# Which engine copies the transposed probabilities out of PSUM: a table by phase, or a fixed rule of even and odd units

## The chip, the cores and the metric

The kernel runs on one core of a Trainium2 chip. The core has a matrix engine (TensorE, PE in the rows), a vector engine (VectorE, DVE), an engine for activation functions (ScalarE, ACT), a general one (GpSimd, POOL) and queues for transfers (DMA). They run side by side and meet only at semaphores. The metric is the device time of one execution in microseconds, lower is better; several executions are timed and the median is given. One further execution is profiled, and all rows come from it.

## What is computed

Four images of 128 channels and 16 x 16 places go through a convolutional attention block, a squeeze and expand block, a sliding window attention with 8 heads, a quantized linear layer, a causal attention with 8 heads and a mixture of 8 experts of which each token uses 2. The two attentions with heads are the part that matters here. Cut down:

```
t = to_tokens(x)                                   # (4, 256, 128)
t = t + window_attention(ln(t), Wq, Wk, Wv, Wo)    # 8 heads, window of 64
t = t + quantized_linear(ln(t), weight, bias)
t = t + causal_attention(ln(t), W_K, W_Q, W_V, W_O)
t = t + experts(ln(t), W_router, W1, b1, W2, b2)   # softmax gates of the best 2 of 8

# each of the two attentions, per image and head:
scores = q @ k.T / sqrt(16), masked
attn   = softmax(scores)
out    = attn @ v
```

## The kernel before

Each of the five engines runs one straight program, written out by hand; there is no scheduler. What stands earlier on an engine runs earlier, whether it is urgent or not, and semaphores alone order the engines among each other.

The four images are worked in pairs, `PAIRS = ((0, 1), (2, 3))`. The two attentions with heads make four phases: phase 0 is the window attention of images 0 and 1, phase 1 that of images 2 and 3, phase 2 the causal attention of images 0 and 1, phase 3 that of images 2 and 3. In the trace phase 1 lies at about 75 to 104 us, phase 2 at 104 to 133 and phase 3 at 133 to 163. Two images of a pair take turns; the first is called n0 and the second n1.

A phase has six units per image. A unit is one PSUM bank of scores, 128 queries by 512 (2 heads with 256 keys, or 4 with 128). Its way through the engines is:

- TensorE makes the scores (L702, L708) in bank `lane[n][u % 2]`;
- VectorE takes the negated maxima (`largest`, L1096);
- ScalarE takes the exponentials with their sums (`exps`, L483), 2 or 4 instructions a unit;
- TensorE turns the probabilities (`turn_probs`, L726) into one single bank, `lane[n][2]`;
- ScalarE (`probs_turned`, L492 and L493, in the rows under L450, a helper's line) or VectorE (L1155) copies that bank into `probT[n]` in SBUF and raises `pT_ready[n]`;
- TensorE multiplies by the values (`mix`, L742), one unit later.

The table `VECTOR_TURNS` (L249) says which units' copy VectorE makes: 0, 2 and 4 in phase 0, only 4 in phases 1 and 2, and 2 and 4 in phase 3. ScalarE makes the others.

Phases 1 to 3 carry work of the other pair beside their own (`ASIDE`). At step 1 VectorE adds the output of the attention before (`add_attention`, L1183, which raises `t_ready`) and then takes the statistics of the normalization that follows (`norm_variance`, L1048 to L1057). GpSimd raises them to the power -1/2 (`power`, L348). At step 2 VectorE applies the result (`norm`, L1062), TensorE turns the normalized tokens (`turn`, L651) and ScalarE copies them to `hT`. At steps 3 and 4 TensorE multiplies them (`product`, L662, in phase 3 L665). In phases 1 and 2 VectorE then adds the bias and quantizes (L1144 and L1190 to L1192, tiles `fy` and `fz`), and GpSimd adds the quantized result to the tokens (L354 to L358). TensorE's next transposes wait for L1144 (`ffn_copied`), since they share its bank.

TensorE's own program has the transposes of tokens between the scores of n1 and the transposes of n1's probabilities. Its first transposes of a phase wait for `t_ready`, since the attention output stood in the same bank.

Of the kernel before, what the change touches and what calls it, by code (L numbers as in the profile page):

```python
# [52 lines left out]
def build(nc, x, packed, w1, w2, routes, out):  # L53
    with ExitStack() as ctx:
# [184 lines left out]
        PHASES = [(a, ns) for a in range(2) for ns in PAIRS]  # L239
# [4 lines left out]
        ASIDE = (None, 1, 1, 3)  # L244
# [1 line left out]

        STATS_STEP, NORM_STEP, TURN_STEP, PRODUCT_STEP, NEXT_STEP = 1, 2, 3, 4, 4

        VECTOR_TURNS = ((0, 2, 4), (4,), (4,), (2, 4))  # L249

        ROUTE_STEP = 4

        LAST_NORM, LAST_ROUTES = 2, 6
# [13 lines left out]
        def other(n):  # L267

            return (n + 2) % B
# [19 lines left out]
        def tiles(ap):  # L289
            return ap.rearrange("q (i c) -> q i c", i=TT)  # L290
# [150 lines left out]
        def _(act):  # L441
# [7 lines left out]
            def copy(dst, src, scale=1.0):  # L449
                return nc.scalar.activation(dst, src, ACT.Copy, scale=scale)  # L450

            def turned(j, n):
                act.wait_ge(lnT_full, normed(j, n))
                if j == 3:
                    copy(xhi[:, n * T:(n + 1) * T], norm_bank(j, n)[:, 0:T])
                if j == 3:
                    copy(acc[:, n * T:(n + 1) * T], norm_bank(j, n)[:, T:2 * T])
                copy(hT[n][:, :], norm_bank(j, n)[:, 0:T]).then_inc(lnT_ready, 1)

            def queries_keys(a, n):  # L460

                act.wait_ge(aqk_full, 2 * (a * B + n) + 1)
                copy(k_parts[n % 2][:, :, :], lane[n][1][:, :].rearrange("r (g t) -> r g t", g=2)
                     ).then_inc(k_hi_ready, 1)
                act.wait_ge(aqk_full, 2 * (a * B + n) + 2)
                copy(q_hi[n % 2][:, :, :], lane[n][0][:, :].rearrange("r (g t) -> r g t", g=2), float(HD) ** -0.5
                     ).then_inc(q_hi_ready, 1)

            def masked_keys(a, n):

                act.wait_ge(k_parts_ready, a * B + n + 1)
                for h in range(HG):
                    last = copy(kM[n % 2][:, h, :], k_parts[n % 2][:, 0, :].bitcast(F32), const("headmask", h, h + 1))
                last.then_inc(kM_act_ready, 1)

            def exps(a, n, u):
                act.wait_ge(max_ready[n], a * UNITS + u + 1)
                if u >= 2:

                    act.wait_ge(pT_full[n], a * UNITS + u - 1)  # L480
                width = unit_width(u)
                for i, h in enumerate(unit_heads(n, u)):
                    last = nc.scalar.activation(  # L483
                        prob[n][:, u % 2, i * width:(i + 1) * width],
                        lane[n][u % 2][:, i * width:(i + 1) * width], ACT.Exp,
                        bias=negmax[n][:, unit_query(u), h:h + 1], accum_out=sums[n][:, unit_query(u), h:h + 1])
                last.then_inc(exp_done[n], 1)

            def probs_turned(a, n, u):
                if u in VECTOR_TURNS[a * 2 + n // 2]:  # L490
                    return
                act.wait_ge(pT_full[n], a * UNITS + u + 1)  # L492
                copy(probT[n][:, u % 2, :], lane[n][2][:, :]).then_inc(pT_ready[n], 1)  # L493

            def exp_of_gap(h):
                act.wait_ge(gap_ready, h + 1)
                of = slice(h * NT // 2, (h + 1) * NT // 2)
                nc.scalar.activation(gap[:, of], gap[:, of], ACT.Exp).then_inc(exp_gap, 1)

            def units(a, ns, aside, a_before):  # L500
                for u in range(UNITS + 1):
                    if u == ROUTE_STEP + 1 and aside == 3:
                        exp_of_gap(0)
                    for n in ns:
                        if aside and (u, n) in ((TURN_STEP - 1, ns[1]), (TURN_STEP, ns[0])):

                            turned(aside, other(n ^ 1))
                        if u >= 1 and not (u == 1 and a_before is not None):
                            probs_turned(a, n, u - 1)
                        if u < UNITS:  # L510
                            exps(a, n, u)
                    if u == 1 and a_before is not None:
                        for n in ns:
                            probs_turned(a, n, 0)

            def inverse_sums_turned(a, n):
                act.wait_ge(rT_full, a * B + n + 1)
                copy(rT[n % 2][:, :], lane[n][2][:, :]).then_inc(rT_ready, 1)
# [69 lines left out]
            for p, (a, ns) in enumerate(PHASES):  # L588
                if p >= 2:
                    for n in ns:  # L590
                        turned(2, n)
                for n in ns:
                    queries_keys(a, n)
                masked_keys(a, ns[1])
                if p == 0:
                    for n in PAIRS[1]:
                        turned(0, n)
                if p:
                    for n in ns:
                        inverse_sums_turned(PHASES[p - 1][0], other(n))  # L600
                units(a, ns, ASIDE[p], PHASES[p - 1][0] if p else None)
            def turn_routes(h):
                act.wait_ge(combT_full, h + 1)
                copy(combT[:, h * 512:(h + 1) * 512], r_bank[h][0:E, :]).then_inc(combT_ready, 1)
# [396 lines left out]
        def _(dve):  # L1001
# [91 lines left out]
            def largest(a, n, u):  # L1093
                dve.wait_ge(s_full[n], a * UNITS + u + 1)
                heads = unit_heads(n, u)
                V.tensor_reduce(negmax[n][:, unit_query(u), heads[0]:heads[-1] + 1],  # L1096
                                lane[n][u % 2][:, :].rearrange("q (h k) -> q h k", h=len(heads)),
                                AX.X, ALU.max, negate=True).then_inc(max_ready[n], 1)
# [33 lines left out]
            def units(a, ns, aside, a_before):  # L1132
                before = [other(n) for n in ns]
                for u in range(UNITS + 1):
                    if u == 1 and a_before is not None:
                        for n in ns:
                            largest(a, n, u)
                        for n in before:
                            add_attention(a_before, n)
                    for n in ns:  # L1140
                        if u == PRODUCT_STEP and aside == 1:

                            dve.wait_ge(ffn_full, other(n) + 1)
                            V.tensor_tensor(fy[n % 2][:, :, :], tiles(lane[n][2][:, T:2 * T]), tiles(const("fb")),  # L1144
                                            ALU.add).then_inc(ffn_copied, 1)
                            quantize(other(n))
                        if u == PRODUCT_STEP and aside == 3:
                            logits(other(n))
                        if 0 < u < UNITS and not (u == 1 and a_before is not None):
                            largest(a, n, u)  # L1150
                        if u == NORM_STEP and aside:
                            norm(aside, other(n))
                        if u - 1 in VECTOR_TURNS[a * 2 + ns[0] // 2]:
                            dve.wait_ge(pT_full[n], a * UNITS + u)
                            V.tensor_copy(probT[n][:, (u - 1) % 2, :], lane[n][2][:, :]).then_inc(pT_ready[n], 1)  # L1155
                    if u == ROUTE_STEP and aside == 3:
                        best_experts(0)
                    if u == ROUTE_STEP + 1 and aside == 3:
                        gates(0)
                    if u == STATS_STEP and aside:  # L1160
                        norm_variance(before)
                    if u >= NEXT_STEP and u - NEXT_STEP < 2 and aside == 1:
                        m = before[u - NEXT_STEP]
                        dve.wait_ge(x3_ready, m + 1)
                        norm_variance([m])
                    if u == NEXT_STEP + 1 and aside == 1:
                        norm(2, before[0])
# [13 lines left out]
            def add_attention(a, n):  # L1181
                dve.wait_ge(wo_full, a * B + n + 1)
                V.tensor_tensor(t[n][:, :, :], tiles(lane[n][2][:, 0:T]), t[n][:, :, :], ALU.add).then_inc(t_ready, 1)  # L1183
                dve.wait_ge(t_ready, a * B + n + 1)
# [294 lines left out]
```

## Time and profile before

| | us |
|---|---|
| median of 3 executions | 261.81 |
| lowest, highest | 261.81, 262.35 |
| the profiled execution | 262.35 |
| its span in the profile | 260.6 |
| TensorE busy | 241.5 (93%) |
| VectorE busy | 205.5 (79%) |
| ScalarE busy | 175.3 (67%) |
| GpSimd busy | 83.6 (32%) |

The span is the time between the first and the last instruction that the profile shows; 1.75 us of the execution's time lie outside of it. A share of busy time is an average over stages that have different limits, so it doesn't tell which engine sets the pace at a given place. In the timelines an instruction's idle time before it and what ended that idle time stand in brackets. Neighbouring rows of one engine may overlap a little, as the next instruction starts while the last one still drains: VectorE's start 0.60 us apart where each lasts 0.68.

### The profile page before, as it was taken

To read this page: it belongs to the slowest core of one execution; us is meant where nothing else is said; L and a number is where in the kernel's file an instruction comes from. 1 tells how busy PE (TensorE), PEld (TensorE's weight loads), DVE (VectorE), ACT (ScalarE), POOL (GpSimd) and SP (SyncE) were. 2 spreads that over 40 slices of the span, in tenths; PEclk is the share of its full clock that TensorE was granted. 3 is DMA by queue.
4 is the path that set the end of the run, shared out by engine and by line. 5 is a ranking of instruction groups with operands and counts; after the bars stand their busy time and mean duration, and the time that the engine had idled before them with its cause. 6 is when DMAs were issued, how large, how long until landed. Compare 5 with 4: busy or idle time off the path is not lost.

```text
span 260.6 us, 4634 instructions
## 1 busy us (share of the span) xinstructions
PE 241.5 (93%) x1545; PEld 179.1 (69%) x1547; DVE 205.5 (79%) x532; ACT 175.3 (67%) x500; POOL 83.6 (32%) x151
## 2 busy tenths in 40 slices
PE   7999879789998999989899898998999999999994
PEld 2787556556765666667576666786788788888882
DVE  3775759976699697987989677579599889599985
ACT  2276344599678976799777986953865395677750
POOL 5200113988898773966540310002200000000000
PEclk9999999999999999999999999999999999999999
DMA  6900000003531320000000000401111000621101
GB/s 196 347 20 3 0 1 0 0 3 87 153 86 27 77 65 0 0 3 0 1 3 1 3 0 3 163 17 28 40 42 43 0 0 20 192 75 40 42 0 40
DMA packets 9318, 11.84 MB, mean 45 GB/s; under 512 B 704, under 2 KB 5952, under 8 KB 9168
## 3 DMA queue, kind: packets, MB, share of 16 engines
q1 hardware_dynamic: 8864, 11.23, 14.1%
q10 hardware_dynamic: 432, 0.33, 0.4%
q8 instruction: 12, 0.20, 0.3%
q14 instruction: 10, 0.08, 0.1%
HBM read 11.00 MB, written 0.56 MB: 44 GB/s over the span
## 4 chain that ended last, share of the span: by engine, by line
PE 52%; DVE 29%; ACT 12%; issue 4%; DMA 1%; POOL 1%; DVEq 0%; SPq 0%; ACTq 0%
DVE negmax L1096 6%; ACT prob L483 5%; PE bank L726 4%; PE bank L674 4%; PE bank L702 4%; PE bank L975 4%; PE bank L972 4%; PE bank L973 4%; PE bank L960 4%; PE bank L962 4%; PE bank L961 4%; PE bank L742 3%; DVE hlo L1350 2%; DVE kM L1084 2%; ACT hb L615 2%
## 5 line engine op out<-in xcount | busy, mean ns | idle before, releaser
L483 ACT ACTIVATE prob<-bank,negmax 128x256 f32<-128x256 f32 (+1 forms) x128 | 52.6, 434 | 8.5 <-DVE negmax L1096 8.3
L615 ACT ACTIVATE hb<-bank,pk 128x512 f32<-128x512 f32 x64 | 42.7, 709 | 17.9 <-PE bank L962 17.9
L1350 DVE TENSOR_TENSOR hlo<-hb,hhi 128x512 fp32r<-128x512 f32 x64 | 42.7, 689 | 12.0 <-ACT hhi L618 10.9
L1096 DVE TENSOR_REDUCE negmax<-bank 128x2 f32<-128x512 f32 (+1 forms) x48 | 32.6, 686 | 12.4 <-PE bank L708 12.3
L726 PE MATMUL bank<-pk,prob 128*128 128x128 f32 x192 | 29.5, 278 | 6.0 <-ACT prob L483 3.3
L726 PEld LDWEIGHTS bank<-pk,prob 128*128 128x128 f32 x192 | 21.8, 142 | 10.9 <-ACT prob L483 5.8
L483 ACT ACTIVATION_READ_ACCUMULATOR prob<-bank,negmax 128x1 f32 x128 | 28.1, 220 | 0.0
L348 POOL TENSOR_TENSOR rstd<-ve,neghalf 128x2 f32<-128x2 f32 x16 | 11.5, 728 | 50.8 <-DVE ve L1057 50.8
L960 PE MATMUL bank<-xhi,w_hi 128*128 128x512 f32 x64 | 25.4, 397 | 0.2
L972 PE MATMUL bank<-hhi,w_hi 128*128 128x512 f32 x64 | 25.3, 395 | 0.0
L450 ACT ACTIVATE probT<-bank 128x512 f32<-128x512 f32 x38 | 22.7, 613 | 3.6 <-PE bank L726 3.3
L975 PE MATMUL bank<-hlo,w_hi 128*128 128x512 f32 x64 | 24.9, 390 | 0.0
L962 PE MATMUL bank<-xhi,w_lo 128*128 128x512 f32 x64 | 24.9, 390 | 0.0
L961 PE MATMUL bank<-xlo,w_hi 128*128 128x512 f32 x64 | 24.9, 389 | 0.0
L973 PE MATMUL bank<-hhi,w_lo 128*128 128x512 f32 x64 | 24.9, 389 | 0.0
L702 PE MATMUL bank<-kM,q_hi 128*128 128x512 f32 x48 | 23.5, 490 | 1.3 <-DVE kM L1084 1.3
L390 POOL TENSOR_TENSOR w_lo<-w_raw,w_hi 128x256 fp32r<-128x256 f32 x32 | 23.4, 732 | 2.6
L618 ACT ACTIVATE hhi<-bank,pk 128x512 fp32r<-128x512 f32 x32 | 22.6, 706 | 0.0
L702 PE MATMUL bank<-kM,q_lo 128*128 128x512 f32 x48 | 18.9, 395 | 0.0
L371 POOL TENSOR_SCALAR kM<-k_parts,pk 128x256 fp32r<-128x256 f32 x32 | 15.2, 495 | 7.1 <-DVE k_parts L1070 7.0
L708 PE MATMUL bank<-pk 128*128 128x512 bf16 (+1 forms) x48 | 17.0, 355 | 0.0
L742 PE MATMUL bank<-probT,vh 128*32 128x128 f32 x384 | 15.5, 279 | 0.2 <-ACT probT L450 0.2
(149 smaller groups left out, 487.6 us busy)
## 6 DMA issues: line engine op xcount, KB each, us to landing
w_raw<-w SPq DMA_DIRECT2D x16, 256.0 KB, 3.1
comb_b<-routes SPq DMA_DIRECT2D x16, 256.0 KB, 3.4
pk<-packed SPq DMA_DIRECT2D x1, 1408.0 KB, 9.3
pk<-packed SPq DMA_DIRECT2D x1, 560.0 KB, 6.0
xs<-x SPq DMA_DIRECT2D x3, 128.0 KB, 3.0
out<-acc SPq DMA_DIRECT2D x3, 128.0 KB, 1.7
xs<-x ACTq DMA_DIRECT2D x1, 128.0 KB, 3.2
out<-acc ACTq DMA_DIRECT2D x1, 128.0 KB, 1.8
```

The costliest lines, as they stand in the source:

```text
L483: last = nc.scalar.activation(prob[n][:, u % 2, i * width:(i + 1) * width], lane[n][u % 2][:, i * width:(i + 1) * width], ACT.Exp, bias=ne ...
L615: nc.scalar.activation(hb[blk % 2][:, j, :], h_bank[j][:, :], ACT.Relu, bias=bias).then_inc(h_ready, 1)
L702: mm(dst[:, :], part[n % 2][:, g, i * 128:(i + 1) * 128], kM[n % 2][:, heads[0]:heads[-1] + 1, 0:width], start=(part is q_hi), stop=False, ...
L726: last = nc.tensor.transpose(lane[n][2][:, i * 128:(i + 1) * 128], prob[n][:, u % 2, i * 128:(i + 1) * 128], ident)
L960: mm(h_bank[j][:, :], w_hi[e][:, 0, chunk], xhi[:, cols], start=True, stop=False)
L961: mm(h_bank[j][:, :], w_hi[e][:, 0, chunk], xlo[:, cols], start=False, stop=False)
L962: mm(h_bank[j][:, :], w_lo[e][:, 0, chunk], xhi[:, cols], start=False, stop=True).then_inc(h_full, 1)
L972: mm(y_bank[blk % 2][:, :], w_hi[e][:, 1, chunk], hhi[blk % 2][:, j, :], start=(j == 0), stop=False)
L973: mm(y_bank[blk % 2][:, :], w_lo[e][:, 1, chunk], hhi[blk % 2][:, j, :], start=False, stop=False)
L975: last = mm(y_bank[blk % 2][:, :], w_hi[e][:, 1, chunk], hlo[blk % 2][:, j, :], start=False, stop=(j == HC - 1))
L1096: V.tensor_reduce(negmax[n][:, unit_query(u), heads[0]:heads[-1] + 1], lane[n][u % 2][:, :].rearrange("q (h k) -> q h k", h=len(heads)), A ...
L1350: V.tensor_tensor(hlo[blk % 2][:, j, :], hb[blk % 2][:, j, :], hhi[blk % 2][:, j, :].bitcast(F32), ALU.subtract).then_inc(hlo_ready, 1)
```

## The change

The table is gone. In all four phases VectorE copies the transposed probabilities of units 0, 2 and 4, and ScalarE those of 1, 3 and 5. Phase 0 had that split already. Units 0 and 2 go from ScalarE to VectorE in phases 1 and 2, unit 0 in phase 3. With two images each that is 10 copies of 48; VectorE has 24 after it and had 14.

```diff
-        VECTOR_TURNS = ((0, 2, 4), (4,), (4,), (2, 4))
...
             def probs_turned(a, n, u):
-                if u in VECTOR_TURNS[a * 2 + n // 2]:
-                    return
                 act.wait_ge(pT_full[n], a * UNITS + u + 1)
                 copy(probT[n][:, u % 2, :], lane[n][2][:, :]).then_inc(pT_ready[n], 1)
...
-            def units(a, ns, aside, a_before):
+            def units(a, ns, aside):
...
-                        if u >= 1 and not (u == 1 and a_before is not None):
+                        if u >= 1 and (u - 1) % 2 == 1:
                             probs_turned(a, n, u - 1)
                         if u < UNITS:
                             exps(a, n, u)
-                    if u == 1 and a_before is not None:
-                        for n in ns:
-                            probs_turned(a, n, 0)
...
-                units(a, ns, ASIDE[p], PHASES[p - 1][0] if p else None)
+                units(a, ns, ASIDE[p])
...
                         if u == NORM_STEP and aside:
                             norm(aside, other(n))
-                        if u - 1 in VECTOR_TURNS[a * 2 + ns[0] // 2]:
+                        if u >= 1 and (u - 1) % 2 == 0:
                             dve.wait_ge(pT_full[n], a * UNITS + u)
                             V.tensor_copy(probT[n][:, (u - 1) % 2, :], lane[n][2][:, :]).then_inc(pT_ready[n], 1)
```

On VectorE, in step 1 of phase 1 (the same in phases 2 and 3), this stood in a row before: the attention outputs of images 0 and 1 are added, then come the statistics for the next normalization (`stats`, `mv`, `ve`), the maxima of unit 2 (`negmax2`) and the normalization itself (`ht0`).

```order
L1183 TENSOR_TENSOR t0<-bank2,t0 128x256
L1183 TENSOR_TENSOR t1<-bank6,t1 128x256
L1048 BN_STATS stats0<-t0 128x6 x2
...
L1057 TENSOR_SCALAR ve1<-mv1 128x2
L1096 TENSOR_REDUCE negmax2<-bank0 128x2
L1062 TENSOR_SCALAR ht0<-t0,mv0,rstd0 128x128 x2
L1096 TENSOR_REDUCE negmax3<-bank4 128x2
L1062 TENSOR_SCALAR ht1<-t1,mv1,rstd1 128x128 x2
L1096 TENSOR_REDUCE negmax2<-bank1 128x4
L1096 TENSOR_REDUCE negmax3<-bank5 128x4
L1144 TENSOR_TENSOR fy0<-bank2,pk 128x256
```

And this stands there now:

```order
L1176 TENSOR_TENSOR t0<-bank2,t0 128x256
L1176 TENSOR_TENSOR t1<-bank6,t1 128x256
L1148 COPY probT2<-bank2 128x512
L1148 COPY probT3<-bank6 128x512
L1041 BN_STATS stats0<-t0 128x6 x2
...
L1055 TENSOR_SCALAR ht1<-t1,mv1,rstd1 128x128 x2
L1089 TENSOR_REDUCE negmax2<-bank1 128x4
L1148 COPY probT2<-bank2 128x512
L1089 TENSOR_REDUCE negmax3<-bank5 128x4
L1148 COPY probT3<-bank6 128x512
L1137 TENSOR_TENSOR fy0<-bank2,pk 128x256
```

The two copies of unit 0 stand between the added tokens and their statistics; those of unit 2 stand one behind each image's maxima of unit 3, ahead of the bias and the quantization (`fy0`). In phase 3 the second pair of copies was there before.

On ScalarE, from step 1 to step 3 of phase 2, this stood in a row before (`prob` are the exponentials, `hT2` and `hT3` the turned tokens of the other pair):

```order
L483 ACTIVATE prob1,sums1<-bank5,negmax1 128x128 x4
L450 ACTIVATE probT0<-bank2 128x512
L450 ACTIVATE probT1<-bank6 128x512
L450 ACTIVATE probT0<-bank2 128x512
L483 ACTIVATE prob0,sums0<-bank0,negmax0 128x256 x2
L450 ACTIVATE hT2<-bank2 128x256
L450 ACTIVATE probT1<-bank6 128x512
L483 ACTIVATE prob1,sums1<-bank4,negmax1 128x256 x2
L450 ACTIVATE hT3<-bank6 128x256
L450 ACTIVATE probT0<-bank2 128x512
L483 ACTIVATE prob0,sums0<-bank1,negmax0 128x128 x4
L450 ACTIVATE probT1<-bank6 128x512
```

And now:

```order
L481 ACTIVATE prob1,sums1<-bank5,negmax1 128x128 x4
L448 ACTIVATE probT0<-bank2 128x512
L481 ACTIVATE prob0,sums0<-bank0,negmax0 128x256 x2
L448 ACTIVATE hT2<-bank2 128x256
L448 ACTIVATE probT1<-bank6 128x512
L481 ACTIVATE prob1,sums1<-bank4,negmax1 128x256 x2
L448 ACTIVATE hT3<-bank6 128x256
L481 ACTIVATE prob0,sums0<-bank1,negmax0 128x128 x4
```

Two copies are gone from behind the exponentials of unit 1 and one from each image ahead of the exponentials of unit 3; nothing else moved. TensorE and GpSimd run the same instructions in the same order as before.

## Rows read from the trace of the kernel before

**Rows 1.** The page: shares of the span in the chain that ended last.

```profile
PE 52%; DVE 29%; ACT 12%; issue 4%; DMA 1%; POOL 1%; DVEq 0%; SPq 0%; ACTq 0%
```

**Rows 2.** Busy us (and instructions) of each engine in phases 1, 2 and 3.

```profile
75.00:104.00 29.00, 26.91 (x224) 18.62 (x227) 24.14 (x65) 23.18 (x85) 20.22 (x36) 1.00 0.20 56
104.00:133.00 29.00, 26.51 (x237) 18.75 (x230) 24.94 (x67) 23.84 (x86) 18.61 (x32) 1.00 0.01 1
133.00:163.00 30.00, 27.92 (x263) 19.91 (x262) 23.60 (x72) 24.31 (x89) 6.65 (x12) 1.00 0.01 1
```

**Rows 3.** Instructions writing probT: ns min/median/max, first and last start, forms.

```profile
L450 ACT ACTIVATE probT<-bank x38: 592/602/673, 20.2 to 160.2; 128x512 f32<-128x512 f32 x38
...
L1155 DVE COPY probT<-bank x14: 674/681/692, 53.8 to 158.3; 128x512 f32<-128x512 f32 x14
```

**Rows 4.** Timeline of TensorE, phase 2: start, us, line, count, [idle <-releaser].

```profile
111.72 1.14 PE L726 MATMUL bank<-pk,prob 128*128 128x128 f32 x8 [0.17 <-DVE t L1183]
...
114.21 0.63 PE L726 MATMUL bank<-pk,prob 128*128 128x128 f32 x4 [0.76 <-ACT probT L450]
...
115.53 0.44 PE L651 MATMUL bank<-pk,ht 128*128 128x128 f32 x2
...
117.93 0.60 PE L726 MATMUL bank<-pk,prob 128*128 128x128 f32 x4
```

**Rows 5.** Timeline of VectorE, phase 2.

```profile
112.12 0.87 DVE L1048 BATCH_NORM_STATS2 stats<-t 128x6 f32<-128x128 f32 x4
...
114.23 0.61 DVE L1062 TENSOR_SCALAR ht<-t,mv,rstd 128x128 f32<-128x128 f32 x2
...
119.97 0.42 DVE L1144 TENSOR_TENSOR fy<-bank,pk 128x256 f32<-128x256 f32 x1
...
121.77 0.69 DVE L1096 TENSOR_REDUCE negmax<-bank 128x2 f32<-128x512 f32 x1 [0.39 <-PE bank L708]
...
123.25 0.77 DVE L1191 TENSOR_SCALAR fz<-fz 128x256 f32<-128x256 f32 x1
124.05 0.29 DVE L1192 TENSOR_SCALAR fz<-fz 128x256 f32<-128x256 f32 x1
```

**Rows 6.** Timeline of GpSimd, phase 2 and, last row, phase 3.

```profile
113.49 1.38 POOL L348 TENSOR_TENSOR rstd<-ve,neghalf 128x2 f32<-128x2 f32 x2 [1.95 <-DVE ve L1057]
...
123.14 0.73 POOL L358 TENSOR_TENSOR t<-t,fz 128x256 f32<-128x256 f32 x1
...
144.25 1.38 POOL L348 TENSOR_TENSOR rstd<-ve,neghalf 128x2 f32<-128x2 f32 x2 [6.88 <-DVE ve L1057]
```

**Rows 7.** Timeline of TensorE, phase 3.

```profile
146.35 0.33 PE L651 MATMUL bank<-pk,ht 128*128 128x128 f32 x1
...
149.18 0.60 PE L726 MATMUL bank<-pk,prob 128*128 128x128 f32 x4
```

**Rows 8.** Timeline of VectorE, phase 3.

```profile
142.94 0.87 DVE L1048 BATCH_NORM_STATS2 stats<-t 128x6 f32<-128x128 f32 x4
...
149.82 0.69 DVE L1155 COPY probT<-bank 128x512 f32<-128x512 f32 x1 [0.18 <-PE bank L726]
...
151.71 0.69 DVE L1155 COPY probT<-bank 128x512 f32<-128x512 f32 x1 [0.50 <-PE bank L726]
152.32 0.17 DVE L1197 COPY lg<-bank 128x16 f32<-128x16 f32 x1
```

**Rows 9.** Timeline of VectorE, phase 1.

```profile
81.33 0.87 DVE L1048 BATCH_NORM_STATS2 stats<-t 128x6 f32<-128x128 f32 x4
...
89.17 0.42 DVE L1144 TENSOR_TENSOR fy<-bank,pk 128x256 f32<-128x256 f32 x1
...
91.08 0.69 DVE L1096 TENSOR_REDUCE negmax<-bank 128x2 f32<-128x512 f32 x1 [0.49 <-PE bank L708]
```

**Rows 10.** Timeline of TensorE, phase 1.

```profile
84.74 0.44 PE L651 MATMUL bank<-pk,ht 128*128 128x128 f32 x2
...
87.14 0.60 PE L726 MATMUL bank<-pk,prob 128*128 128x128 f32 x4
```

## The prediction

> **What bounds the kernel now.** I read the chain of waits first: TensorE holds 52% of it, but VectorE 29% and ScalarE only 12% [rows 1]. So moving work from ScalarE to VectorE takes from the engine that holds less of the chain. The windows of the three phases concerned show both engines with room on average: VectorE is busy 24.1, 24.9 and 23.6 us, ScalarE 23.2, 23.8 and 24.3 [rows 2]. By sums, then, the work is already balanced in phase 1 and VectorE is ahead in phase 2. The sums do not decide it; the timelines do. In each phase they show three stretches. At step 1 TensorE waits for ScalarE: 0.76 us in phase 2 until the copies of unit 0 are done [rows 4]. In steps 2 and 3 TensorE works nearly without a gap. From step 4 on, in phases 1 and 2, VectorE is the pace: it last waits for TensorE ahead of n0's maxima of unit 4, 0.49 and 0.39 us [rows 5, 9], and from there to the end of the phase it waits for nothing but one power on GpSimd.
>
> **Step 1: the copies of unit 0, phases 1 to 3.** A copy lasts 0.60 us on ScalarE and 0.68 on VectorE [rows 3], where the next instruction starts 0.60 after it. On VectorE the two now stand ahead of the statistics, and they can't start when the tokens are added, because the transposes that they read start only at that point. In phase 2 these start at 111.72, eight of them; four take about 0.63 [rows 4], so the first copy starts at about 112.39 (0.04 from one engine to the next, as from 149.18 + 0.60 to 149.82 [rows 7, 8]), the second at 112.99, and the statistics at 113.60 in place of 112.12 [rows 5]. That is a delay of 1.48, of which 1.2 is work and the rest waiting.
>
> Behind the statistics are the power, the normalization, TensorE's transposes of tokens, and then everything on TensorE. The power starts at 113.49 + 1.48 = 114.97, its first half is done 0.74 later (114.23 - 113.49, where the normalization starts [rows 5, 6]) at 115.71, the normalization lasts 0.61, and TensorE's transposes of tokens can start at 116.37. They start at 115.53 now [rows 4], set by ScalarE's later copies and not by this path. So the delay that gets through is 0.84; the other 0.64 is what ScalarE's relief gives back: the 0.76 wait is gone, and a new one stands behind it. Phase 3 by the same sum: 144.25 + 1.48 + 0.74 + 0.61 + 0.05 = 147.13 against 146.35, 0.78 [rows 6, 7]. Phase 1: the statistics move from 81.33 to 82.81; with the 1.37 from statistics to power of phase 2, and the same rest, 85.58 against 84.74, 0.84 [rows 9, 10]. TensorE has no gap in the step after this, so nothing wins it back. In phase 3 that is all: **+0.78**.
>
> **Step 3: the copies of unit 2, phases 1 and 2.** Phase 3 has them on VectorE already and shows their price. There TensorE turns n0's probabilities of unit 2 at 149.18, and VectorE is through with both copies at 152.32 [rows 7, 8], 3.14 later, as the second copy waits 0.50 for transposes that come behind TensorE's product for the tokens. In phase 2 TensorE's row is at 117.93 + 0.84 = 118.77, so VectorE is free for the bias and the quantization at 121.91 in place of 119.97 [rows 4, 5]: 1.94 later. It had 0.39 us of idle time ahead of the maxima of unit 4, which goes. What is left is 1.55, and VectorE's row has no gap to take it up. Phase 1: 87.14 + 0.84 + 3.14 = 91.12 against 89.17, less 0.49, which is 1.46 [rows 9, 10]. ScalarE saves two copies there, but it then waits for the maxima, and TensorE's transposes wait for `ffn_copied`, which is late by the same.
>
> **The quantization against GpSimd.** GpSimd starts to add the first image's quantized result when VectorE hands it over. Its last of three operations runs from 123.14 to 123.87, and VectorE's second step on the second image takes 0.77 beside it, where the step behind it takes 0.29 with GpSimd done [rows 5, 6]. After the change GpSimd's operations start 1.94 later and VectorE's 1.55, so relative to VectorE they lie 0.39 later and meet one more of its three steps. That costs another 0.77 - 0.29 = 0.48; I take 0.45 each in phases 1 and 2, and nothing as the other bound. The Trainium skill has this as a lock, not a sharing (page SBUF — State Buffer, section Who interferes with whom): a VectorE operation that uses two ports and a GpSimd operation can't run at once, and the one that comes second waits to the end of the first. The trace agrees: 123.25 + 0.77 is 0.15 behind the end of GpSimd's row. By a sharing instead the total overlap would be the same as now and the term zero.
>
> **The sum.** 1.46 + 1.55 + 0.78 + 0.90 = 4.69. All other instructions of the program are the same and in the same order, phase 0 included, and no transfer is due in these phases that a delay of 5 us would meet; the expert stage starts late by the sum of the delays and has the same work. The profiled execution took 262.35, so 267.0 for it; the median of the three is 0.54 lower, so **266.5**.
>
> **Bounds.** From below: suppose that only the delay of the normalization gets through in every phase and unit 2 costs nothing beyond it; 0.84 + 0.84 + 0.78 = 2.5, or 264.3. From above: suppose VectorE's idle time takes up nothing; 10 copies at 0.60, and the wait of 0.28 ahead of the first copies three times, is 6.8, or 268.6. The lock's two ends lie inside.
>
> **Rivals.**
> A, the gain. TensorE waited 0.76 us for ScalarE in phase 2 [rows 4], and phases 1 and 3 have the same order. If the statistics had slack, so that the normalization never held TensorE, three such waits would go: 262.35 - 2.3, or 259.5 as a median. ScalarE's row for it: two more copies leave ahead of the exponentials of unit 3. Against it: in the trace the normalization's path has only 0.64 us of slack to 1.48 of delay. It decides at the point where the power, the normalization and the transposes of tokens come later than ScalarE's copies did. I give it 0.08. The Trainium skill would lead one to this rival (page TensorEngine Tiling (Array Packing), section PSUM Bottleneck): both ScalarE and VectorE should empty PSUM. Both do before and after; an even split in count isn't an even split of load.
> B, VectorE as the bound everywhere: every copy costs its full 0.60 and more meetings with GpSimd come on top, 268.6 or above. For it: 24.1 and 24.9 of 29 us busy before 2.4 us are added [rows 2]. Against it: the idle times of 0.39 and 0.49 and the slack of 0.64 are real. 0.11.
> C, no difference: a delay at step 1 is taken up by the wait of ScalarE that goes, and the one at step 3 by VectorE's idle time, 261.8. It needs TensorE's transposes of tokens to start no later than at 115.53. 0.06.
>
> **How the numbers follow.** The forecast has 0.72, B 0.11, A 0.08, C 0.06; 0.03 is for what I don't see. Faster by over 0.2% (which is about what a measurement of this kernel can tell from no change) 0.09, within it 0.06, slower 0.85. The range from 264.1 to 268.7 holds the forecast with both ends of its unknown costs and the near part of B.
>
> **What would show it.** Each step has its row. VectorE's copies of unit 0 start some 0.65 us behind TensorE's first transposes of a phase, and the statistics start 1.4 to 1.5 us later after `t` is added than before. TensorE's idle time ahead of the transposes of unit 1 is gone, and one of about 1.5 us or more ended by `ht` stands ahead of L644's (now) transposes of tokens. The distance from the projections of one phase to those of the next grows by about 1.9 in phases 1 and 2 and by 0.8 in phase 3, with nothing before or behind. L1191's counterpart has a second slow step at its side. The forecast is wrong if the statistics turn out not to be what TensorE waits for next, or if VectorE has idle time left between the bias of the second image and the end of phase 1 or 2.

## The result, and the profile after

| | before | after |
|---|---|---|
| median, us | 261.81 | 270.0 |
| lowest and highest of 4 | 261.78, 262.35 | 268.59, 271.11 |
| profiled execution, us | 262.35 | 268.04 |
| its span, us | 260.6 | 266.2 |
| mean granted clock of TensorE | 1.00 | 0.994 |

The changed kernel is slower by a ratio of 1.029 (95% interval 1.024 to 1.035). The forecast was 266.5 in a range up to 268.7; the direction was right, the time lies outside. Two things stand out. The times are spread over 2.5 us where those of before lie within 0.6, and the granted clock is below 1. The two belong together, as 20 executions of the changed kernel with their clocks show:

```
mean granted clock      executions   us
0.994                   4            267.98 to 268.30
0.990 and 0.991         5            268.14 to 268.75
0.987                   5            269.14 to 270.63
0.978 and 0.981         6            270.80 to 271.37
```

Their median is 269.2, so the four executions behind the 270.0 lie on the long side. None has 1.00. The kernel before had 0.992 to 1.00, and 261.39 to 262.97 us, in 47 further executions. Two executions count in no comparison of this document, as they lie far above all others of their kernel: one of the changed kernel, at 274.95 us with a clock of 0.969, and one of the run with the statistics first, at 280.67 us with 0.852.

The page of the changed kernel shows the chain of waits, the counterpart of [rows 1], and the granted clock in 40 slices:

```profile
PEclk9999999999999999999999889999999999999999
...
PE 46%; DVE 36%; ACT 8%; issue 4%; DMA 2%; POOL 2%; SPq 0%; DVEq 0%; ACTq 0%
```

VectorE holds 36% of the chain in place of 29%, TensorE 46 in place of 52 and ScalarE 8 in place of 12. Two slices, at about 146 to 160 us, show a lower clock. The windows of the three phases, with their ends where they lie now, answer to [rows 2] (span, then busy us of TensorE, its weight loads, VectorE, ScalarE, GpSimd, then the granted clock):

```profile
75.00:106.00 31.00, 27.24 (x232) 18.80 (x231) 27.05 (x70) 21.72 (x81) 20.45 (x36) 1.00 0.17 49
106.00:138.00 32.00, 27.46 (x234) 19.45 (x236) 28.13 (x71) 22.77 (x84) 18.97 (x33) 1.00 0.01 2
138.00:168.00 30.00, 26.85 (x250) 19.06 (x243) 23.18 (x72) 21.99 (x85) 5.42 (x10) 0.94 0.00 1
```

In this execution the clock fell in phase 3 alone. VectorE's timeline in phase 2 answers to [rows 5]:

```profile
112.32 0.93 DVE L1176 TENSOR_TENSOR t<-bank,t 128x256 f32<-128x256 f32 x2
113.62 1.29 DVE L1148 COPY probT<-bank 128x512 f32<-128x512 f32 x2 [0.36 <-PE bank L719]
114.82 0.86 DVE L1041 BATCH_NORM_STATS2 stats<-t 128x6 f32<-128x128 f32 x4
...
122.60 0.69 DVE L1148 COPY probT<-bank 128x512 f32<-128x512 f32 x1 [0.54 <-PE bank L719]
123.21 0.41 DVE L1137 TENSOR_TENSOR fy<-bank,pk 128x256 f32<-128x256 f32 x1
...
125.57 0.87 DVE L1183 TENSOR_SCALAR fz<-fy 128x256 f32<-128x256 f32 x1
126.47 0.78 DVE L1184 TENSOR_SCALAR fz<-fz 128x256 f32<-128x256 f32 x1
127.29 0.29 DVE L1185 TENSOR_SCALAR fz<-fz 128x256 f32<-128x256 f32 x1
```

The two copies of unit 0 stand between the added tokens and the statistics and wait 0.36 for the transposes; n1's copy of unit 2 waits 0.54 and stands ahead of the bias. Two of three steps on the second image are slow now, 0.87 and 0.78, where one of 0.77 and one of 0.39 were. In the kernel before, the first of the three was

```profile
122.82 0.39 DVE L1190 TENSOR_SCALAR fz<-fy 128x256 f32<-128x256 f32 x1
```

TensorE's timeline answers to [rows 10, 4 and 7]; these are rows of phase 1 (the first) and phase 2:

```profile
84.96 0.41 PE L644 MATMUL bank<-pk,ht 128*128 128x128 f32 x2 [1.82 <-DVE ht L1055]
...
112.88 1.14 PE L719 MATMUL bank<-pk,prob 128*128 128x128 f32 x8 [0.17 <-DVE t L1176]
...
114.46 0.63 PE L719 MATMUL bank<-pk,prob 128*128 128x128 f32 x4
...
117.66 0.41 PE L644 MATMUL bank<-pk,ht 128*128 128x128 f32 x2 [1.99 <-DVE ht L1055]
```

And these are phase 3's, where the clock falls:

```profile
145.76 1.14 PE L719 MATMUL bank<-pk,prob 128*128 128x128 f32 x8 [0.16 <-DVE t L1176]
...
150.47 0.30 PE L644 MATMUL bank<-pk,ht 128*128 128x128 f32 x1 [1.93 <-DVE ht L1055]
...
152.40 0.79 PE L695 MATMUL bank<-kM,q_hi 128*128 128x512 f32 x1
152.99 0.63 PE L695 MATMUL bank<-kM,q_lo 128*128 128x512 f32 x1
```

The wait of 0.76 for ScalarE is gone, and one of 1.82, 1.99 or 1.93 us for the normalized tokens has come. In phase 3 the score matmuls behind it take 0.79 and 0.63 where they take 0.47 and 0.40 at other places. The windows of 2 us give the clock there:

```profile
148.00:150.00 2.00, 0.54 (x3) 0.10 (x1) 1.91 (x12) 0.92 (x2) 1.01 (x2) 1.00 0.00 0
150.00:152.00 2.00, 1.53 (x20) 1.39 (x24) 1.44 (x5) 1.55 (x8) 0.36 (x1) 0.90 0.03 8
152.00:154.00 2.00, 2.00 (x16) 0.91 (x7) 0.00 (x0) 1.47 (x6) 0.73 (x1) 0.50 0.00 0
154.00:156.00 2.00, 2.00 (x12) 1.60 (x10) 1.19 (x2) 1.04 (x4) 0.03 (x1) 0.74 0.00 0
```

TensorE was busy 0.54 of 2 us, and shortly behind that it ran at half speed, 1.2 GHz of 2.4.

**Where the time went, phase by phase.** The start of `add_attention` marks each phase: 80.37, 111.16 and 141.98 before, 79.60, 112.32 and 145.19 after. The transposes of the routes (L939, now L932) at 161.47 and 167.16 end phase 3. The distances are 30.79, 30.82 and 19.49 before, 32.72, 32.87 and 21.97 after: +1.93, +2.05 and +2.48. What lies ahead of phase 1 is 0.77 shorter in this execution and what lies behind 0.1 shorter, which leaves the 5.6 us between the spans.

### The profile page after: what moved, and what is told of

The parts are those of the page before. It is cut to its first block, busy times and chain, and to the rows that moved or that the text cites. A ratio compares the mean times of both kernels' runs of the same rounds, so it can differ in the third digit from the quotient of the medians.

```text
span 266.2 us, 4637 instructions
## 1 busy us (share of the span) xinstructions
PE 241.4 (91%) x1545; PEld 179.3 (67%) x1547; DVE 212.0 (80%) x542; ACT 171.7 (64%) x490; POOL 83.7 (31%) x151
## 4 chain that ended last, share of the span: by engine, by line
PE 46%; DVE 36%; ACT 8%; issue 4%; DMA 2%; POOL 2%; SPq 0%; DVEq 0%; ACTq 0%
DVE negmax L1089 7%; PE bank L667 4%; DVE probT L1148 4%; PE bank L968 4%; PE bank L966 4%; PE bank L965 4%; PE bank L953 4%; PE bank L719 4%; PE bank L955 4%; PE bank L954 3%; PE bank L695 3%; ACT prob L481 3%; DVE hlo L1343 2%; DMA pk<-packed 2%; PE bank L735 2%
## 5 line engine op out<-in xcount | busy, mean ns | idle before, releaser
L448 ACT ACTIVATE probT<-bank 128x512 f32<-128x512 f32 x28 | 16.9, 606 | 5.9 <-PE bank L719 5.6
L1148 DVE COPY probT<-bank 128x512 f32<-128x512 f32 x24 | 16.2, 684 | 3.7 <-PE bank L719 3.7
```

## The experiments

All times are medians of several executions; the kernel before, run on the same chip beside each group, had 261.6 to 261.8. "The distances" are the three just defined, from each run's own trace.

**TensorE's gap filled.** The changed kernel, with idle matmuls where TensorE waits for the normalized tokens:

```diff
                             pe.wait_ge(pT_ready[n ^ 1], a * UNITS + at - 1)
+                            if job is turn and n == ns[1]:
+                                keep_clock(lane[n ^ 1][2], 7)
                             job(aside, other(n ^ 1))
```

> The changed kernel, with seven matmuls of 512 columns on unused data put on TensorE in each of phases 1 to 3, in the gap ahead of the first transposes of tokens that wait for the normalization (their bank is free there and is written over). Theory 1: the changed kernel's time over 266.5 us and its spread (268.6 to 271.1) come from TensorE's granted clock, which falls to half behind the new gap of 1.8 to 1.9 us, in one phase of some executions and in two or three of others. The gap is filled, so the clock stays at full speed (1.00) in every execution, the time is 266.4 to 266.8 and the spread goes below 0.7 us. Rival (the spread comes from transfers or from GpSimd meeting VectorE at other places): 270 us with the same spread, or somewhat more, as TensorE has more to do.

Measured: 266.91 us (266.09 to 267.36, ratio 1.019, interval 1.017 to 1.021), clock 1.00 in four executions and 0.998 in one. The windows of phase 3, at the same places:

```profile
148.00:150.00 2.00, 1.68 (x9) 0.71 (x9) 1.91 (x12) 0.90 (x2) 0.99 (x2) 1.00 0.03 8
150.00:152.00 2.00, 1.95 (x26) 1.23 (x24) 1.46 (x5) 1.61 (x8) 0.39 (x1) 1.00 0.00 0
152.00:154.00 2.00, 2.00 (x17) 1.52 (x13) 0.81 (x2) 1.98 (x9) 0.74 (x1) 1.00 0.00 0
```

More work on TensorE made the kernel 3.1 us faster (2.3 against the median of the 20 executions) and halved its spread (1.3 us in place of 2.5; I had expected below 0.7). Its distances are 32.65, 32.81 and 20.31: +1.86, +1.99 and +0.82 over before. The first two hardly differ from those of the changed kernel, whose clock had held in those phases; the third lost 1.66 us, which was the clock. The rival falls.

**Unit 0 alone**, on the kernel before:

```diff
-        VECTOR_TURNS = ((0, 2, 4), (4,), (4,), (2, 4))
+        VECTOR_TURNS = ((0, 2, 4), (0, 4), (0, 4), (0, 2, 4))
```

> The kernel before, with only the copies of unit 0 moved to VectorE in phases 1 to 3 (six copies). Theory 1: each phase gets the delay of the normalization, 0.9 to 1.0 us as the trace after shows, 2.8 in all, and behind each gap of 1.8 us the granted clock may fall, at 1.5 us each time: 264.6 without a fall, 266.1 with one, 267.6 with two, so a median near 267 and a spread as wide as that of the changed kernel. Rival (the load of VectorE, 10 copies at 0.6 to 0.8 us each, sets the time): 6 copies are 60% of the 8.2 us, 266.7, without a spread by the clock.

Measured: 266.21 us (265.98 to 267.24; 1.017, interval 1.015 to 1.020), clock 0.994 in the profiled execution. Its distances are 31.78, 33.35 and 20.37: +0.99, +2.53, +0.88. The clock fell in phase 2, behind a gap of 1.99 us, and that phase alone is long. One window shows the clock at 0.50:

```profile
118.00:120.00 2.00, 2.00 (x19) 1.08 (x12) 0.58 (x2) 1.41 (x5) 1.71 (x5) 0.50 0.00 0
```

Four of the five executions have 0.994, and the longest, 267.24, has 0.984. The median is that of one fall (266.1), below the 267 that I took for the likeliest, and the spread of 1.3 us is narrower than I expected. The rival's 266.7 is only 0.5 off, so the median decides little; the distances do, as a load without the clock would not lengthen one phase by 1.5 us more than the two others.

**Unit 2 alone:**

```diff
-        VECTOR_TURNS = ((0, 2, 4), (4,), (4,), (2, 4))
+        VECTOR_TURNS = ((0, 2, 4), (2, 4), (2, 4), (2, 4))
```

> The kernel before, with only the copies of unit 2 moved to VectorE, in phases 1 and 2 (four copies). Theory 1: nothing of the normalization is delayed, so there is no new gap on TensorE and the clock stays at 1.00 in every execution. VectorE comes to the quantization 1.1 us later, less 0.4 to 0.5 us of idle time, in each phase, and GpSimd's additions meet one more of its steps: 0.6 to 1.1 us a phase, 263.1 to 264.0. Rival (load of VectorE): 4 of 10 copies, 40% of 8.2 us, 265.1. Second rival (unit 2's copies cost nothing alone, as their delay only counts behind that of unit 0): 261.8.

Measured: 263.51 us (263.38 to 264.53; 1.007, interval 1.005 to 1.009), clock 0.999. The distances are 31.74, 31.76 and 19.48: +0.95, +0.94, 0. Both rivals fall. VectorE's timeline in phase 2 shows the mechanism alone, the wait of n1's copy ahead of the bias and two slow steps:

```profile
120.66 0.69 DVE L1155 COPY probT<-bank 128x512 f32<-128x512 f32 x1 [0.55 <-PE bank L726]
121.26 0.41 DVE L1144 TENSOR_TENSOR fy<-bank,pk 128x256 f32<-128x256 f32 x1
...
123.95 0.70 DVE L1191 TENSOR_SCALAR fz<-fz 128x256 f32<-128x256 f32 x1
124.69 0.77 DVE L1192 TENSOR_SCALAR fz<-fz 128x256 f32<-128x256 f32 x1
```

**Unit 0 alone, gap filled** (both edits above):

> Only unit 0 moved, as in the run of that name, and TensorE's gap filled with seven matmuls as in the first run. Theory 1: the clock stays at 1.00, and what is left is the delay of the normalization alone, 3 times 0.9 to 1.0: 264.5 to 264.9 with a spread below 0.7. Rival (no effect of the clock): the same time as the kernel with unit 0 moved and no filling.

Measured: 264.6 us (264.02 to 267.18; 1.013, interval 1.009 to 1.016), clock 1.00 in the profiled execution. Its distances are 31.69, 31.69 and 20.32: +0.90, +0.87, +0.83. Unit 0 without the clock costs 2.60 and unit 2 costs 1.89 by the distances; the filled changed kernel has 4.67, so the two add up within 0.2. Two executions lie beyond the spread that I expected. The one at 265.65 has a clock of 0.994, as after a fall, so the filling did not keep the clock every time. The one at 267.18 has 1.00, and what it had is open, as it was not profiled.

**Unit 0 of phase 3 alone**, two copies:

```diff
-        VECTOR_TURNS = ((0, 2, 4), (4,), (4,), (2, 4))
+        VECTOR_TURNS = ((0, 2, 4), (4,), (4,), (0, 2, 4))
```

> The kernel before, with only the copies of unit 0 of phase 3 moved to VectorE (two copies). Theory 1: one delay of 0.9 to 1.0 us, and one gap of 1.9 us on TensorE, behind which the granted clock falls in some executions: near 262.7 where it stays, near 264.2 where it falls, and nothing above 264.8. Rival (a copy costs VectorE 0.6 and TensorE's clock is not concerned): 263.0 with no second level.

Measured: 263.82 us (262.60 to 264.34; 1.007, interval 1.005 to 1.009). The six executions fall into two groups by their clocks: 264.06, 264.27 and 264.34 with 0.993 to 0.994, and 262.60, 263.01 and 263.59 with 0.997 to 1.00. The upper group is as expected, the lower one is spread wider. The profiled one, 264.34, has the fall, in the one phase that has the gap:

```profile
144.00:146.00 2.00, 0.96 (x7) 0.49 (x5) 2.00 (x12) 0.64 (x2) 0.59 (x1) 1.00 0.04 8
146.00:148.00 2.00, 1.11 (x8) 1.11 (x8) 1.76 (x6) 1.47 (x6) 0.78 (x2) 0.85 0.00 0
148.00:150.00 2.00, 2.00 (x20) 1.10 (x18) 0.00 (x0) 1.92 (x7) 0.73 (x1) 0.50 0.00 0
150.00:152.00 2.00, 2.00 (x13) 1.33 (x11) 0.82 (x2) 0.57 (x3) 0.00 (x0) 0.80 0.00 0
```

Its third distance is 21.91, against 20.32 with the gap filled: one fall costs 1.59 us. Two copies of 0.68 us cost up to 2.4.

**Statistics ahead of the copies of unit 0**, in the changed kernel:

```diff
                         for n in before:
                             add_attention(a_before, n)
+                    if u == STATS_STEP and aside:
+                        norm_variance(before)
...
-                    if u == STATS_STEP and aside:
-                        norm_variance(before)
```

> The changed kernel, with the statistics of the next normalization back ahead of VectorE's copies of unit 0 in phases 1 to 3. Theory 1 (place in VectorE's program, not the number of copies, delays the normalization): the statistics start right behind the added tokens again, at the old distance of 0.96 us. The normalization itself still stands behind the copies, so TensorE's transposes of tokens come about 0.6 us later than in the kernel before instead of 0.9 to 1.0, and its idle time is split into two gaps of 0.6 to 1.1 us, behind which the clock should stay at 1.00. With unit 2's cost of 2.2 as it was: 265.3 to 266.2, with a spread below 0.8. Rival (the load decides): as the changed kernel with its gap filled, 266.9, and a fallen clock in some executions, so near 270.

Measured: 266.86 us without the execution at 280.67, and 267.4 with it (1.021, interval 1.018 to 1.024), clock 1.00 in the profiled execution. In phase 2 TensorE shows the two gaps:

```profile
114.15 1.14 PE L719 MATMUL bank<-pk,prob 128*128 128x128 f32 x8 [0.17 <-DVE t L1176]
...
116.65 0.63 PE L719 MATMUL bank<-pk,prob 128*128 128x128 f32 x4 [0.76 <-DVE probT L1150]
...
118.76 0.41 PE L644 MATMUL bank<-pk,ht 128*128 128x128 f32 x2 [0.89 <-DVE ht L1055]
```

A miss in size. In phase 2 it is 4.61 us from the first transposes to L644, against 3.81 before and 4.78 after, so the place of the statistics is worth 0.17 there and not 0.3: GpSimd now works on weights beside the normalization, which takes 1.00 for its first image in place of 0.60. The distances are 32.81, 32.54 and 19.85, against 32.65, 32.81 and 20.31 of the filled kernel: 0.16 more, 0.27 less and 0.46 less, 0.57 less in all. So the place of the statistics matters, but by less than I expected and not alike in the phases. With two short gaps in place of the long one the clock was 1.00 in three executions and 0.992 in two, at 267.94 and 267.95: it did not hold every time.

**TensorE's transposes of tokens later**, in the changed kernel and in the one before. On TensorE:

```diff
+                            if job is turn and n == ns[1]:
+                                continue
...
                 if u >= 2:
                     mix(a, ns, u - 2)
+                if aside and u == TURN_STEP - 1:
+                    pe.wait_ge(pT_ready[ns[0]], a * UNITS + TURN_STEP - 1)
+                    turn(aside, other(ns[0]))
```

And on ScalarE:

```diff
-                        if aside and (u, n) in ((TURN_STEP - 1, ns[1]), (TURN_STEP, ns[0])):
+                        if aside and (u, n) == (TURN_STEP, ns[0]):
                             turned(aside, other(n ^ 1))
...
                         if u < UNITS:
                             exps(a, n, u)
+                        if aside and (u, n) == (TURN_STEP - 1, ns[1]):
+                            turned(aside, other(n ^ 1))
```

> The changed kernel, with TensorE's first transposes of tokens moved behind the transposes of n1's probabilities of unit 1 and the products of unit 0, and ScalarE's copies of those tokens moved behind the exponentials of n1's unit 2. Theory 1: the gap of 1.8 to 1.9 us on TensorE holds 1.0 us of work that was ready, so it shrinks to about 0.9, the clock stays at 1.00, and the delay of 0.9 to 1.0 a phase is gone: what is left is unit 2's cost, 263.5 to 264.5. Rival (VectorE is the bound all through phases 1 and 2, whatever TensorE does): the delay stays, 266.5 to 267.

> The kernel before with the same move of TensorE's transposes of tokens. Theory 1: there they were not what TensorE waited for, ScalarE's copies were, so little changes: 261.3 to 262.2. Rival (the order of TensorE costs in the kernel before too): 259 to 260.5.

Measured: 265.86 us (1.016, interval 1.013 to 1.018) in the changed kernel, 262.96 (1.004, interval 1.002 to 1.006) in the one before. In the changed kernel the clock is 0.997 to 1.00 in five executions (0.991 in the sixth, at 267.0), but only a part of the delay goes: the distances are 32.33, 32.51 and 20.17, 0.76 less in all than those of the filled kernel. The trace of phase 2 shows the next thing in line, at once:

```profile
117.87 0.41 PE L646 MATMUL bank<-pk,ht 128*128 128x128 f32 x2 [0.98 <-DVE ht L1061]
...
119.59 0.41 PE L646 MATMUL bank<-pk,ht 128*128 128x128 f32 x2 [0.62 <-DVE ht L1061]
```

The second image's transposes wait another 0.62 for its own normalization. Both expectations were too low, by 1.4 and 0.8 us: I had followed one wait and not the one behind it. In the kernel before, the transposes of unit 2 then wait 0.29 for ScalarE's `hT`.

**One image's copy of unit 2**, in the kernel before (n0's alone, in phases 1 and 2, goes to VectorE; ScalarE's test has the same addition):

```diff
+        VECTOR_TOO = ((1, 2, 0), (2, 2, 0))
...
-                        if u - 1 in VECTOR_TURNS[a * 2 + ns[0] // 2]:
+                        if u - 1 in VECTOR_TURNS[a * 2 + ns[0] // 2] or (a * 2 + n // 2, u - 1, n % 2) in VECTOR_TOO:
```

> The kernel before, with only n0's copy of unit 2 moved to VectorE in phases 1 and 2 (two copies). It falls into idle time of 0.66 us that VectorE has ahead of n1's maxima of unit 3, and VectorE doesn't wait for n1's transposes. Theory 1: the cost of unit 2 comes from the second image's copy, which waits behind TensorE's product and stands ahead of the quantization; so this one is free, or gains what ScalarE saves: 261.0 to 262.0. Rival (each copy costs VectorE's 0.6): 262.9.

Measured: 261.97 us (1.001, interval 0.9995 to 1.0025): no difference. Its distances are 30.90, 30.91 and 19.50, so n0's copy costs at most 0.1 a phase. By subtraction the rest of unit 2's 0.94 us a phase belongs to n1's copy; that one was not moved alone.

**The opposite direction:** unit 4 of phases 1 and 2 to ScalarE.

```diff
-        VECTOR_TURNS = ((0, 2, 4), (4,), (4,), (2, 4))
+        VECTOR_TURNS = ((0, 2, 4), (), (), (2, 4))
```

> The kernel before, with the copies of unit 4 in phases 1 and 2 given to ScalarE (four copies, the opposite direction to the change). Theory 1: from the quantization to the end of phases 1 and 2 VectorE is the pace and ScalarE waits 0.18 to 0.63 us for it three times, so taking 1.2 us a phase from VectorE helps until ScalarE is the pace, at about 0.3 us a phase less: 260.8 to 261.8. Rival (the old table was best at each entry): 262.5 or more.

Measured: 262.16 us (1.003, interval 1.002 to 1.004). Slightly slower, between my expectation and the rival. No kernel of this study beats the one before with the whole computation.

**GpSimd's part in the quantization**, with and without the change. In both kernels the first two of GpSimd's three operations are left out:

```diff
                 y, z = fy[n % 2], fz[n % 2]
-                G.tensor_tensor(z[:, :, :], z[:, :, :], y[:, :, :], ALU.subtract).then_inc(ffn_step, 1)
-                pool.wait_ge(ffn_step, 2 * n + 1)
-                G.tensor_tensor(z[:, :, :], z[:, :, :], y[:, :, :], ALU.add).then_inc(ffn_step, 1)
-                pool.wait_ge(ffn_step, 2 * n + 2)
```

> The changed kernel with its gap filled (266.9), with two of GpSimd's three operations on each quantized image left out (the subtraction and the addition that only round). Theory 1: with one operation left GpSimd is done ahead of VectorE's three steps on the second image, which then last 0.29 each in place of 0.29, 0.70 and 0.77 (phase 1) and 0.87, 0.78 and 0.29 (phase 2): 1.9 us less, 265.0. To be read beside the kernel before with the same left out. Rival (the meeting of GpSimd and VectorE costs the same before and after the change): the distance of the two stays at the 5.1 us that the pair has with all three operations.

> The kernel before with two of GpSimd's three operations on each quantized image left out, as in the run above. Theory 1: of VectorE's steps on the second image only those of 0.77 and 0.39 go back to 0.29, 1.0 us in phases 1 and 2 together, so 260.8, and the distance to the filled kernel above is 4.2 in place of 5.1: the difference is what the change added in meetings. Rival: 261.8, as VectorE's time there is not on the path; then the term was none.

Measured: 264.11 us and 260.45 us, 0.9 and 0.35 below what I expected. The medians are 3.7 apart in place of 5.2, a difference of 1.5 where I had 0.9. The distances are cleaner, as they hold only phases 1 and 2: leaving it out saves 1.03 and 1.21 in the filled kernel, 0.50 and 0.74 in the kernel before. So the change added 0.53 and 0.47, 1.00 in all. The durations of VectorE's steps on the second image say nearly the same: beyond 0.29 each they add up to 0.47 and 0.58 us a phase in the kernel before and 0.89 and 1.06 in the filled one, 0.90 more in all. The rest of the 1.5 is not in the distances: with GpSimd's operations left out, medians and distances are both 3.7 apart, and with all of them the medians are 5.2 apart and the distances 4.67. The runs don't place that 0.5. With GpSimd done early, VectorE's steps on the second image in the filled kernel are at their short time:

```profile
92.87 0.29 DVE L1181 TENSOR_SCALAR fz<-fy 128x256 f32<-128x256 f32 x1
93.20 0.29 DVE L1182 TENSOR_SCALAR fz<-fz 128x256 f32<-128x256 f32 x1
93.53 0.29 DVE L1183 TENSOR_SCALAR fz<-fz 128x256 f32<-128x256 f32 x1
```

## Why the prediction was wrong, step by step

- **What bounds the kernel:** held in the main. The sums of busy time said little, and the chain moved toward VectorE. One reading was wrong: besides the power, VectorE waits 0.82 and 0.83 us for ScalarE's `k_parts` at the end of phases 1 and 2 (at 101.95 and 132.77). It took up nothing of the delay, as the distances below show.
- **Step 1, the copies of unit 0:** held in mechanism and size. The statistics were 1.54 us late against 1.48 reckoned (114.82 - 112.32 against 112.12 - 111.16). The phase's cost was 0.78 to 0.84 in the forecast and is 0.82 to 0.90 with the clock held. The sentence that the 0.76 us wait goes and a new one stands behind it is what the trace shows, at 1.8 to 2.0 us.
- **Step 3, the copies of unit 2:** held in mechanism and size. With step 1 and the quantization the forecast has 1.91 for phase 1 and 2.00 for phase 2, and the filled kernel has 1.86 and 1.99. The one-image run points to n1's copy as what costs.
- **The quantization against GpSimd:** 0.90 forecast, 0.90 by the lengthened steps, and 1.00 by the pair of runs that leaves out two of GpSimd's operations. So the engines do not meet at semaphores alone.
- **The sum:** this is where it failed. It is 4.69, and the same distances of the filled kernel add to 4.67. But the sentence "all other instructions of the program are the same" took every matmul at its old duration. The prediction named a gap of about 1.5 us or more on TensorE, as a thing to look for, and priced it as a wait alone. Behind the gap the granted clock can fall to half, at 1.6 to 1.7 us a time; the rows show it in phases 2 and 3, and no profiled execution had it in phase 1. The missing term is the 3.1 us between 270.0 and the filled kernel's 266.9, or 2.3 from the median of the 20 executions. The bound from above, 268.6, lacked it too. The other 0.4 us, from 266.5 to 266.9, is not in the three distances and stays open.
- **The rivals:** A and C fell. B forecast 268.6 or above, which the median meets, but by luck: VectorE's idle time and the path's slack did take up what the forecast said, and with the clock held the time is 266.9.

In this case's rows a gap of 1.93 us stands ahead of a stretch at clock 0.50, and with the gap filled the clock stays at 1.00. The Trainium skill describes such falls (page TensorE: Matmul & The Clock Gate, section HAM oscillation — how this bites in real kernels): waits between stretches of matmuls let the clock fall again, so that the next stretch starts slow. The trace agrees in kind: 0.50 at 152 to 154 us, behind the gap that ends at 150.47. The kernel before has a hint in its own code: `keep_clock` puts idle matmuls into TensorE's program at the start, where it would wait.

Not settled: why the clock falls behind a gap of the same length in one phase and not in the next. Phases 1 and 2 of the profiled execution had gaps of 1.82 and 1.99 us and kept 1.00, phase 3 had 1.93 and lost it; in the run with unit 0 alone it was phase 2, with 1.99. That the executions at 0.987 had two falls and those at 0.978 to 0.981 three is inferred from the mean clock, which comes down by 0.006 to 0.007 a step, and from the time, which rises by about 1.5 a step; only an execution at 0.994 was profiled. The five at 0.990 and 0.991 have the time of one fall and a clock between one and two, which this count does not explain.

## What to carry to other kernels

When a change lets TensorE wait at a new place, price the wait and then ask what the engine's clock does behind it: a gap of 2 us in a stretch that was busy before cost up to 1.7 us more than its own length, and a wider spread over executions (3.4 us in 20, against 1.6 in 47 of the kernel before). A few idle matmuls in the gap are the quickest test. An even split of copies between two engines in count says nothing: the same 0.68 us copy cost at most 0.1 us a phase at one place (n0's unit 2) and some 0.8 at another (n1's unit 2), as n1's waits 0.54 us for TensorE and stands ahead of the quantization.

## What the runs showed of the hardware that was not expected

- The cost of a fall is much the same in the three places where rows show it: 1.66 us (changed kernel, phase 3), 1.66 (unit 0 alone, phase 2: 33.35 against 31.69 filled) and 1.59 (unit 0 of phase 3 alone).
- Two gaps of 0.76 and 0.89 us, with work between them, went with a clock of 1.00 in the profiled execution and of 0.992 in two others of that kernel. No execution of the changed kernel, with one gap of 1.8 to 2.0 us a phase, had a mean above 0.994.
- Leaving out two of GpSimd's operations on the quantized tokens saves the kernel before 0.50 and 0.74 us a phase and the filled one 1.03 and 1.21, though these instructions are the same in both: only their offset to VectorE's is another.
